# A fused tokenizer and transformer layer: the next group's first scores and their clip move between the down products

## The edit

The scores of the next group's sample 0 are issued between down product 1 and down product 2 (in the pass without down products: ahead of the first `weighted`), and their clip is the first work of VectorE after the first two `result`s (there: ahead of `key_mass(it, 0)`). As the slot of `sc` is then still in use, the clip writes into the second buffer of the logarithms (`lnp[1]`), and the two logarithms of sample 0 read from there; the second waits, by a new wait, until `weighted` of sample 0 has read the slot. The very first group is as before.

```diff
+        def clipped(g, s):
+            return lnp[0:S, 1, :] if g and s == 0 else sc[0:S, s, :]
...
-                act.activation(lnp[0:S, s % 2, :], sc[0:S, s, :], ACT.Ln, bias=1.0)
-                act.activation(sc[0:S, s, :], sc[0:S, s, :], ACT.Ln, bias=1.0, scale=-1.0).then_inc(ln_ready, 1)
+                if it and s == 0:
+                    act.wait_ge(pv_done, (it - 1) * G + 1)
+                act.activation(lnp[0:S, s % 2, :], clipped(it, s), ACT.Ln, bias=1.0)
+                act.activation(sc[0:S, s, :], clipped(it, s), ACT.Ln, bias=1.0, scale=-1.0).then_inc(ln_ready, 1)
...
                 dve.wait_ge(s_done, g * 2 * G + 2 * s + 2)
-                dve.tensor_scalar(sc[0:S, s, :].rearrange("p (b n) -> p b n", b=4),
+                if g and s == 0:
+                    dve.wait_ge(x_ready, g * G)
+                dve.tensor_scalar(clipped(g, s).rearrange("p (b n) -> p b n", b=4),
...
                 for t in (0, 1) if down else ():
                     result(it - 1, t)
+                if out_ and score:
+                    clip(it + 1, 0)
                 if out_:
                     key_mass(it, 0)
                 for t in (2, 3) if down else ():
...
-                    if score:
+                    if score and (s or not out_):
                         clip(it + 1, s)
...
                     if s >= 0 and 0 in now:
                         weighted(it, s, before, now)
-                    if s >= 0 and 1 in now:
+                    if s >= (1 if 0 in now else 0) and 1 in now:
                         scores(it, s, before)
...
+                    if s < 0 and {0, 1} <= now and -1 not in now:
+                        scores(it, 0, before)
                     for t in DOWN_AT.get(s, ()) if -1 in now else ():
                         down(it, t, before, now)
+                        if s < 0 and t == 1 and 1 in now:
+                            scores(it, 0, before)
```

## What the kernel has to compute

```python
cos = jnp.einsum('bhsd,bhtd->bhst', q, k)              # q, k of unit length, head size 16
g_dist = jnp.arccos(jnp.clip(cos, -1.0 + EPS, 1.0 - EPS))
attn_score = (1.0 + g_dist) ** (-3.2)
n_r = jnp.sum(attn_score, axis=-1)
n_c = jnp.sum(attn_score, axis=-2)
k_tilde = (n_r ** -1)[..., :, None] * attn_score * (n_c ** -1)[..., None, :]
probs = k_tilde / jnp.maximum(jnp.sum(k_tilde, axis=-1, keepdims=True), 1e-12)
out = jnp.einsum('bhst,bhtd->bhsd', probs, v)
# h = h + out @ w_out.T + b_out, then the MLP:
h = h + (silu(xn @ wg.T) * (xn @ wu.T)) @ wd.T
```

## The kernel as it stood

| | |
|---|---|
| time, median of 3 (lowest, highest) | 941.02 us (938.39, 948.5) |
| the profiled execution: its own time / its span | 945.72 us / 943.9 us |
| busy, share of the span | PE 82%, DVE 66%, ACT 68%, POOL 50% |
| chain that ended last | PE 40%, DVE 27%, ACT 8%, issue 5%, POOL 2% |
| its lines | gate/up (L1608) 11%, down (L1626) 9%, key_mass (L1364) 7%, clip (L1308) 6%, projection (L1669) 4%, scores (L1543) 2% or less |
| clip, `DVE ... L1308` | 64 of 1495 ns, 95.4 us |
| key_mass, `DVE ... L1364` | 64 of 1506 ns, 96.4 us |

### Its profile

How to read it: one execution, slowest core, us unless ns; L and a number is a source line. 1 busy time by engine, 2 the same in 40 slices (tenths; PEclk the granted TensorE clock), 3 DMA queues, 4 the chain that set the end, 5 groups by cost and what they waited for, 6 DMA issues and landing times.

```text
span 943.9 us, 17694 instructions
## 1 busy us (share of the span) xinstructions
PE 778.1 (82%) x7146; PEld 646.7 (69%) x7146; DVE 626.1 (66%) x1305; ACT 642.3 (68%) x692; POOL 470.9 (50%) x417
## 2 busy tenths in 40 slices
PE   4969564766698988898889989888988899879788
PEld 3844232645477877787778777777887697768687
DVE  0567542578786688659765975696678657955762
ACT  1232101489878897889688879878997799798420
POOL 3353500250975558547654855585566643754121
PEclk9999855757599999999999999999999999999999
DMA  8920001201002000100110011001100100010000
GB/s 292 365 106 1 0 1 47 67 1 34 1 2 68 1 31 22 48 1 31 34 35 15 16 35 34 15 17 34 35 16 16 34 1 16 16 34 16 16 1 29
DMA packets 24130, 37.41 MB, mean 40 GB/s; under 512 B 2113, under 2 KB 21185, under 8 KB 23921
## 3 DMA queue, kind: packets, MB, share of 16 engines
q1 hardware_dynamic: 22048, 29.40, 9.8%
q0 software_dynamic: 2000, 6.88, 2.2%
HBM read 30.57 MB, written 10.75 MB: 44 GB/s over the span
## 4 chain that ended last, share of the span: by engine, by line
PE 40%; DVE 27%; ACT 8%; issue 5%; POOL 2%; DVEq 1%; DMA 0%; SPq 0%; ACTq 0%; POOLq 0%
PE ps L1608 11%; PE ps L1626 9%; DVE key_mass L1364 7%; DVE scores L1308 6%; PE ps L1669 4%; PE ps L1520 3%; PE ps L1570 2%; DVE stats L1245 2%; ACT scores L1124 2%; PE ps L1543 2%; ACT scores L1127 2%; PE ps L1594 1%; PE ps L1639 1%; PE ps L1649 1%; PE ps L1583 1%
## 5 line engine op out<-in xcount | busy, mean ns | idle before, releaser
L985 POOL TENSOR_TENSOR scores<-ln_one_plus_cos,scores 82x1312 f32<-82x1312 f32 x60 | 179.1, 2990 | 80.0 <-ACT scores L1092 43.0
L1608 PE MATMUL ps<-x2T,w_gate_up 128*128 128x328 f32 x384 | 93.4, 324 | 17.1 <-DVE oT L1345 11.7
L1364 DVE TENSOR_REDUCE key_mass<-scores 82x16 f32<-82x1312 f32 x64 | 96.4, 1506 | 12.7 <-ACT scores L1145 12.7
L1308 DVE TENSOR_SCALAR scores<-ps 82x1312 f32<-82x1312 f32 x64 | 95.4, 1495 | 10.5 <-PE ps L1543 10.3
L1345 DVE TENSOR_TENSOR oT<-ps,oT 128x328 f32<-128x328 f32 x96 | 47.6, 495 | 79.4 <-ACT oT L1136 79.4
L979 POOL TENSOR_TENSOR v_weighted<-v_weighted 82x256 f32<-82x256 f32 x64 | 39.3, 614 | 105.8 <-DVE v_weighted L1367 105.6
L1608 PE MATMUL ps<-x2T,w_gate_up_lo 128*128 128x328 f32 x384 | 89.6, 314 | 0.0
L1608 PE MATMUL ps<-x2T_lo,w_gate_up 128*128 128x328 f32 x384 | 89.0, 313 | 0.0
L1091 ACT ACTIVATE ln_one_plus_cos<-scores 82x1312 f32<-82x1312 f32 x64 | 82.4, 1287 | 8.9 <-DVE scores L1308 6.4
L1001 POOL CAST hidden_high<-oT 128x328 fp32r<-128x328 f32 x64 | 29.4, 459 | 109.9 <-DVE oT L1349 109.9
L1608 PEld LDWEIGHTS ps<-x2T,w_gate_up 128*128 128x128 f32 x384 | 63.2, 189 | 28.6 <-DVE oT L1345 13.5
(11 more groups left out here) (220 smaller groups left out, 2031.9 us busy)
## 6 DMA issues: line engine op xcount, KB each, us to landing
tokens<-in_txt SPq DMA_DIRECT2D x1, 4928.0 KB, 38.8
h_in<-tokens SPq DMA_DIRECT2D x16, 256.0 KB, 3.1
h_bias<-tokens SPq DMA_DIRECT2D x16, 256.0 KB, 3.3
out<-h SPq DMA_DIRECT2D x16, 256.0 KB
patches<-in_patches SPq DMA_DIRECT2D x1, 2304.0 KB, 23.8
h_in<-tokens SPq DMA_DIRECT2D x16, 128.0 KB, 3.5
h_bias<-tokens SPq DMA_DIRECT2D x16, 128.0 KB, 3.3
patches<-in_patches SPq DMA_DIRECT2D x1, 1536.0 KB, 17.2
```

Source lines behind the costliest of these rows:

```text
L985: pool.tensor_tensor(sc[0:S, s, :], lnp[0:S, s % 2, :], sc[0:S, s, :], ALU.subtract).then_inc(x_ready, 1 if g else 2)
L1308: dve.tensor_scalar(sc[0:S, s, :].rearrange("p (b n) -> p b n", b=4), ps[0:S, b0:b0 + 4, 0:2 * PAIR], -1.0 + COS_EPS, 1.0 - COS_EPS, ALU.m ...
L1364: dve.tensor_reduce(place, sc[0:S, s, :].rearrange("p (h q) -> p h q", q=S), AX.X, ALU.add).then_inc(mass_ready, 1)
L1608: last = pe.matmul(bank(b, HALF), w_[:, c, feats], x_[:, c, toks], start=(n == 0), stop=(n == len(terms) - 1))
```

## A guess before measuring

The prediction took TensorE to become the limit, so that VectorE's saved clip would not arrive. Six passes at about 0.5 us (+3.0) plus pass 0 (+2.4) gave +5.4 us on 941.0, that is 946.5 us, range 939 to 953.

## Measured

The kernel now needs 1.8% more time.

| | before | after |
|---|---|---|
| median (lowest to highest) | 942.95 us (938.39 to 948.5), 4 executions | 958.64 us (957.28 to 965.04), 4 executions |
| the profiled execution: its own time / its span | 945.72 / 943.9 us | 957.28 / 955.5 us |
| ratio after to before, 95% interval | | 1.0177 [1.0102, 1.0252] |

The change makes the kernel slower by 1.8% (interval 1.0 to 2.5%), some 16 us, and the measured time is above the forecast range.

The account below looks back on a forecast made before the run.

Parts of the forecast that it names:

- two terms: Passes with down products: later down 5, six passes, +3.0 us; pass 0: scores and clip ahead of key_mass, +2.4 us.
- the less likely side: TensorE's hole ahead of weighted 1 grows, half clock in more passes, four losing some 1.5 us more: 952.5 us; slower by over 1%: 0.18.
- the shift: Scores of sample 0 ahead of down 2 and 3 make down 5 and all behind it about 0.5 us later per pass.
- The rival: Follow-up theory for passes 1 to 6: later result 3 and key_mass 1 cost 2 us each, clock an accident; no chance given.
- The clip's 1.5 us: VectorE's clip moves into its hole before the first key_mass, saving about 1.5 us per pass, but waits for down 4 and 5 instead.
- Pass 0, forecast +2.4 us: No hole in pass 0: scores (0.8 us) and clip (1.5 us) stand ahead of key_mass and GpSimd's scaling, +2.4 us.

## Looking back

### Why the prediction was wrong

**Forecast and outcome.** The forecast was 946.5 us (939 to 953) from 941; the kernel took 958.64 us against 942.95, 1.8% slower. The sum had two terms, both of the right sign: half a us in each of six passes because the scores now stand ahead of down 2 and 3, and 2.4 us in pass 0. (As added up they give 946.4 us, and pass 0's 0.8 and 1.5 us give 2.3.) In what follows, down t is a down product of the group before, weighted s the product of TensorE that takes the scores and values of sample s, key_mass s the sum of VectorE that must come ahead of it, and passes are counted from 0. Falls of the clock and lengths of passes are read from one profiled execution of each kernel.

**Main cause: the step that failed is the clock, which the sum took as unchanged.** The forecast knew the case, the hole of TensorE ahead of weighted 1 growing "from about 1 to 2 us" and half clock behind it "in more passes", and gave it 952.5 us, but as the less likely side. In the profiled execution it happened in every pass: the hole grew from 0.96 us, with another gap of 0.54 us ahead of weighted 0, to 2.31 us in one piece, and the granted clock fell to 0.50 behind it in all six passes 1 to 6, against two before. Filling the hole with three further copies of the scores, whose result nobody reads, brought the six passes from 545.7 to 532.6 us and the kernel to 945.64 us, with no fall behind weighted 1. So half clock is at least 13.1 us of the changed kernel's passes; 10.9 us of it lie between key_mass 2 and key_mass 3, right behind the hole (42.7 against 31.9 us over the six passes), the rest elsewhere in the passes, for the most part in falls later in a pass. The kernel before had some of it too. An estimate from these figures: its six passes take 533.6 us, and 532.6 less six shifts of 0.64 us (below) would be 528.7, so it lost 4.9 us to such falls. The net price of the clock is then 13.1 less 4.9, 8.2 us of the 12.1 us that these passes lost, and the shift the other 3.9.

**The rival fell.** That the later order alone makes a pass 2 us longer is excluded by the same kernel with the hole filled: it has the new order in full, and a pass takes 90.64 us against 90.00. From the other side, the kernel before with 7 of the 8 matmuls of the scores of sample 0 left out, so with less to do and in the old order, showed half clock behind weighted 1 in six of six passes, and 540.2 us for the six passes. Its whole time scattered too much (937.8 us at a mean granted clock of 0.934 to 955.2 us at 0.907) to be a verdict by itself.

**The shift, forecast 0.5 us per pass, came out near:** 0.64 us measured. Result 3, VectorE's addition of down 3, came 0.93 us later than before, counted from result 0, and the wait of 0.22 us for the clip went away. As forecast, VectorE then waited for down 4 and 5: 0.62 and 0.14 us with the hole filled.

**The clip's 1.5 us, forecast as not arriving, did not arrive.** It moved into VectorE's hole, where it is free, and key_mass 2 came 1.4 us sooner behind key_mass 1 (2.06 against 3.49 us in pass 4), but VectorE then waited for down 4, 2.25 us in that pass at half clock and 0.62 us with the hole filled: TensorE set the pace. Even with the clock kept up, nothing of it reached the end.

**Pass 0, forecast +2.4 us, cost some 4.** The forecast let the scores start when VectorE had finished the last q/k unit. They also wait for the head masks that GpSimd makes from those units, 5.57 us of work that began at the first unit; TensorE started 1.15 us after VectorE was done. The scores at half clock took 1.40 us where 0.8 was reckoned, and the clip 1.52. Together the first key_mass came 4.1 us after the last unit instead of at once, and 0.2 us of it was made good by the first key_mass of pass 1. Another 1.0 us that the profile after shows within pass 0 is not the change: in the kernel with the hole filled, whose pass 0 is the same, the stretch took 29.05 us, as before (29.04), and half clock ended 6 us sooner. With pass 0 in the old order all this was gone in the trace, and the kernel took 950.55 us.

**Both together account for the change.** With pass 0 in the old order and the hole filled, the kernel took 941.88 us, a ratio of 0.9982 [0.995, 1.0015] to before. What remains, six shifts of 0.64 us, is offset by falls of the clock that the kernel before has and this one has not. A rough check over whole executions: at the same mean granted clock, 0.917, the kernel after took 957.3 us and the kernel before 948.3 and 948.4, so some 9 us are left that the clock does not explain; pass 0 and six shifts are 4 and 3.8. Against the sum, then, the clock is 8.2 us where it had nothing, pass 0 some 1.6 us and the shifts 0.8 us more than reckoned.

The Trainium skill, page "TensorE: Matmul & The Clock Gate", section "HAM oscillation — how this bites in real kernels", describes a loop whose waits let the matrix clock drop in each round, so that the cost is paid every time and not once. The trace agrees that the fall returns in each round: six falls in six passes, and in pass 4 weighted 2 started 5.92 us after weighted 1 instead of 4.29 with the hole filled. The waits of that loop are for transfers and longer; here a wait of 2.31 us was enough. The Trainium skill, the same page, section "What's actually happening", says that the gate has two settings only, 1.2 and 2.4 GHz. The rows agree: where a whole window lies in one state it reads 0.50 or 1.00, and the transposes take 1.08 or 0.64 us.

### What to carry to other kernels

A short job of TensorE that stands in a wait may be what keeps its clock up. Before such a job is moved, add up the gaps on either side of it and of the job before, and price half clock on whatever TensorE does behind it as the likely case and not as a side case, above all if the trace before already shows falls at that place. And an instruction moved to the head of an in-order engine holds back all behind it until its own inputs are there: list every wait of its producer (here GpSimd's masks for the q heads), not only the last one seen.

### What the runs showed that was not expected

Short idle gaps were enough to bring half clock on. By the gaps of TensorE ahead of weighted 0 and weighted 1, over passes 1 to 6 of the profiled executions:

| gap ahead of weighted 0, of weighted 1, us | sum | passes with a fall | kernel |
|---|---|---|---|
| none, 0.46 | 0.46 | 0 of 12 | hole filled (two kernels) |
| 0.54, 0.96 | 1.50 | 0 of 4 | before, passes 1, 2, 4, 5 |
| 0.75, 0.81 | 1.56 | 1 of 1 | before, pass 3 |
| none, 1.57 | 1.57 | 5 of 7 | before, pass 6; one more copy of the scores ahead of down 2 |
| 0.54 or 0.75, 1.26 or 1.10; in pass 6 none, 1.87 | 1.80 to 1.87 | 6 of 6 | before with most of the scores of sample 0 left out |
| none, 2.31 | 2.31 | 12 of 12 | the change; the change with pass 0 as before |

The falls follow the sum of the two gaps better than the longer one: 0.54 and 1.26 us brought the clock down each time, a single 1.57 us not always. The passes of an execution are much alike and follow each other at nearly equal times, so they are not separate trials, and what decides for one gap was not tried.

Work without a result can pay: 24 matmuls per pass (48 in the trace's records) that nobody reads made the changed kernel faster by 13 us, though not faster than before (945.64 against 942.36 us).
